# Queries as Strassen block products in a two-layer attention kernel, and norm rows moved to ScalarE

## The chip, the cores and the metric

One core of one Trainium2 chip. The metric is the device time of one execution of the whole program, in microseconds (us); lower is better. PE is TensorE, DVE is VectorE, ACT is ScalarE, POOL is GpSimd, SP issues the DMAs.

## The reference

Four residual blocks act on `x` (4 batches x 256 tokens x 512), each on a layer norm of `x`: a cross attention with 32 heads of 128, 4 key/value heads, keys from 64 context tokens and the 256 tokens themselves; a dense layer with routed LoRA; a second cross attention to the context alone; a gated feed-forward layer. All is float32.

```python
x = x + _L0_xattn_ref(_layernorm(x), ctx, Wq, Wk, Wv, Wo)   # q = latents @ Wq, softmax(q k^T) v, @ Wo
x = x + _L0_ffn_ref(_layernorm(x), ...)                     # base + top-2 LoRA
x = x + _L1_xattn_ref(_layernorm(x), ctx, ...)
x = x + _L1_ffn_ref(_layernorm(x), ...)
```

## The kernel before

Each float32 product is made of three matmuls on values split in a rounded part (`hi`) and a remainder (`lo`): hi x hi, lo x hi, hi x lo (`product`, lines 1765 to 1767). So every value that PE reads is split first: ACT or POOL writes the rounded part, DVE or POOL subtracts it.

The first attention runs 64 steps: 16 pairs of heads, 4 batches each. A step `t` of each engine has four units `u` = 0..3 (a head and half a batch) and works on several stages at once: queries for step `t`, scores, maximum and exponential of `s = t - 2`, transposes of the probabilities of `s - 1`, PV of `s - 2`, output projection of `s - 4`. The order on each engine is written out by hand in its `step`; engines meet only at semaphores, which count, and each engine works strictly in order. Steps run in loops of 8 (`UNROLL`), so `k` is `t` modulo 8 and `k % 4` the place of a step in its pair.

In a unit PE does scores (3 matmuls of 320 columns), three transposes (line 1869), in units 0 and 2 half of a query block (6 matmuls of 512 columns, accumulated in `psQ`), in units 1 to 3 a third of PV, in units 1 and 3 half of the projection. DVE takes the negated maximum (line 1371), the remainders of O (1385), of the transposed probabilities (1394) and of the queries (1380), adds projections into `xres` (1365), and last in a unit writes the reciprocal `rinv` of the *preceding* unit (1402). ACT copies rounded parts (961 queries, 968 O, 974 probabilities) and takes exponentials (982). POOL waits for `rinv` of a unit and normalises its probabilities in two instructions (711, 715); ahead of these, in some steps, it splits the weights of the next pair: `split_wq` (682, 685; 512 wide, one of two slots each) and `split_wo` (692, 694; 1024 wide). PE transposes a step's probabilities in the next step and waits for POOL's count then.

After the last step come the second norm (`ln_stats`, `ln_std` on ACT, `ln_scale` and `ln_apply` on DVE, line 1316), the router, the dense layer, the third norm in the same way, then the second attention (POOL's `folded` and others). The fourth norm takes its rows on ACT (`ln_rows`, line 903). The feed-forward layer already uses block products: seven instead of eight, with sums of weight blocks on POOL (`combine`, lines 809 to 814, 256 wide).

Of the kernel before, what the change touches and what calls it, by code (L numbers as in the profile page):

```python
# [25 lines left out]
P = 128  # L26
# [34 lines left out]
def build(nc, x, ctxT, wq0, wk0, wv0, wo0, wbT, bb, rl, lbT, wq1T, wkv1, bkv, wo1, bo,  # L61
          gateT, upT, downT, gs, us, ds, out):
    with ExitStack() as ctx:
# [113 lines left out]
        spare = flat[:, 0:512]  # L177
        held = [[xn[:, 2 * w + n, :] for n in range(2)] for w in range(2)]
# [50 lines left out]
        vcscr0 = nc.dram_tensor("vcscr0", (KV0 // 2, S2, B, 2, 2, HD), F32).ap()  # L229
        kscr1 = nc.dram_tensor("kscr1", (KV1, P, 2, B, S2), F32).ap()  # L230
# [4 lines left out]
        const_in, b1_in = sem("const_in"), sem("b1_in")  # L235
# [42 lines left out]
        class AttentionSems:  # L278
            def __init__(self, n):
# [7 lines left out]

                self.wo_sum, self.wo_added = sem(f"a{n}_wo_sum"), sem(f"a{n}_wo_added")
# [42 lines left out]
        bias_hi, bias_lo, bias_rows = sem("bias_hi"), sem("bias_lo"), sem("bias_rows")  # L331
        f1_in = [[sem(f"f1_in{w}{r}") for r in range(2)] for w in range(2)]
# [73 lines left out]
        def _(sp):  # L406
# [22 lines left out]
            def const_loads():  # L429
# [4 lines left out]
                sp.dma_start(rl_raw[:], rl).then_inc(const_in, 16)  # L434
# [29 lines left out]
            def load_wq(p, j):  # L464
                wait(sp, a.wq_split[j], p)
                sp.dma_start(wq_raw[:, j, :], wq0[2 * p + j]).then_inc(a.wq_in[j], 16)
# [11 lines left out]
            def load_v(hp, hh, b):  # L478
# [5 lines left out]
                for z in range(2):  # L484
                    sp.dma_start(V[S2 * z:S2 * z + S2, b, KT - 1, 0, :].bitcast(F32),
                                 vcscr0[hp, :, b, z, hh, :]).then_inc(a.v_in[b], 16)

# [53 lines left out]
            for dp in range(1, PPG):  # L541
                load_wq(dp + 1, 0)
                load_wq(dp + 1, 1)
                load_wo(dp + 1)
            group(0, 1, False)
            group(1, 0, False)
            group(1, 1, True)
# [7 lines left out]
            sp.wait_ge(bias_lo, 1)  # L555
            sp.wait_ge(consts, 2)
            for n in range(2):
                for z in range(2):
                    sp.dma_start(brow[z:z + 1, n, :].bitcast(F32),
                                 bias_hl[n:n + 1, z, :].bitcast(F32)).then_inc(bias_rows, 16)  # L560

            def folded_loads():
# [5 lines left out]
                def step(i, k):  # L568
# [20 lines left out]
                    if k % B == 2 and (not known or 1 <= g <= KV1):  # L589

                        if not known or g >= 3:
                            sp.wait_ge(a.vw, 8 * g - 14)
                        par = (k // B + 1) % 2
# [6 lines left out]
                sp.wait_ge(a0.wq_split[0], PAIRS)  # L600
                sp.wait_ge(a0.wq_split[1], PAIRS)
# [11 lines left out]
            folded_loads()  # L613
            sp.dma_start(ds_bc[:], ds.partition_broadcast(P)).then_inc(const_in, 16)
# [42 lines left out]
        def _(pool):  # L657
            pool.memset(ident[:], 0.0).then_inc(consts, 1)
            pool.memset(brow[:].bitcast(F32), 0.0).then_inc(consts, 1)
# [15 lines left out]
            def attention():  # L675
# [12 lines left out]
                def split_wo(p, par):  # L688
                    pool.wait_ge(a.wo_in, 16 * (p + 1))
                    wait(pool, a.wo_sum, 2 * B * (p - 1))  # L690
                    settled(pool)
                    pool.tensor_scalar(wo[:, 0, par], wo_raw[:], 1.0, 1.0, ALU.mult, ALU.mult).then_inc(a.wo_hi, 1)
                    pool.wait_ge(a.wo_hi, p + 1)
                    pool.tensor_tensor(wo[:, 1, par], wo_raw[:], wo[:, 0, par], ALU.subtract).then_inc(a.wo_split, 1)

                def step(i, k):
                    t = UNROLL * i + k
                    s, ks = t - 2, (k - 2) % UNROLL
                    live = not isinstance(t, int) or 0 <= s < STEPS
                    if k % 4 == 3 and not (isinstance(t, int) and t + 1 >= STEPS):  # L700
                        split_wq(2 * i + (k + 1) // 4, 0)
                    if k % 4 == 0 and not (isinstance(t, int) and t >= STEPS):
                        split_wq(2 * i + k // 4, 1)
                    if k % 4 == 2 and not (isinstance(t, int) and t >= STEPS):
                        split_wo(2 * i + k // 4, (k // 4) % 2)
                    if live:
                        for u in range(UNITS):
# [8 lines left out]
                                               1.0, ALU.mult, ALU.mult).then_inc(a.norm, 1)  # L716

                for t in range(-1, UNROLL - 1):
                    step(t // UNROLL, t % UNROLL)
                with pool.Fori(0, STEPS // UNROLL - 1) as i:  # L720
# [3 lines left out]
                for t in range(STEPS - 1, STEPS + 2):  # L724
                    step(t // UNROLL, t % UNROLL)

            attention()

            def folded():
# [45 lines left out]
                pool.wait_ge(a0.q, STEPS)  # L775
# [13 lines left out]
            def scale_dn(n):  # L789
                pool.wait_ge(f1_dn_float, n + 1)  # L790
                if n == 0:
                    pool.wait_ge(const_in, 16 * 6)
# [56 lines left out]
        def _(act):  # L849
# [39 lines left out]
            def ln_std(q, b):  # L889

                act.wait_ge(ln_var, B * q + b + 1)
                if q == 0 and b == 0:
                    act.wait_ge(consts, 3)
# [3 lines left out]
            def ln_rows(q, b):  # L897

                act.wait_ge(ln_shift, b + 1)
                for tt in range(TPB * b, TPB * b + TPB):  # L900
                    if tt >= 4:
                        act.wait_ge(ln_T_done, NT * q + tt - 3)
                    act.activation(xn[:, tt % 4, :], xres[:, tt, :], ACT.Identity, bias=shift[:, tt:tt + 1],
# [35 lines left out]
            def attention():  # L939
                a, nkt, keys = a0, KT, KEYS  # L940

                def step(i, k):
# [6 lines left out]

                    for u in range(UNITS):  # L950
                        if u == 3 and live(t):
# [39 lines left out]
                act.wait_ge(const_in, 16 * 5)  # L991
                act.activation(bias_hl[:, 0, :], bias_raw, ACT.Copy).then_inc(bias_hi, 1)
                with act.Fori(1, STEPS // UNROLL) as i:
# [10 lines left out]
            ln_std(1, 0)  # L1004
            ln_std(1, 1)
            ln_hi(1, 0)
            act.activation(rlw[:, 0, :], rl_raw[:], ACT.Copy).then_inc(f0_hi, 1)
            ln_std(1, 2)
            ln_hi(1, 1)
# [1279 lines left out]
```

## Time and profile before

| | us |
|---|---|
| median of 3 runs (1369.78 to 1371.28) | 1370.27 |
| the profiled execution | 1367.06 |
| its span, first to last instruction | 1365.3 |
| PE busy | 1321.0 (97%) |
| DVE / ACT / POOL busy | 906.0 / 734.3 / 633.0 |

The span is what the trace shows; the execution's time has some 1.8 us around it. A busy time counts each instruction's whole duration, and instructions of PE and DVE overlap their successors, so rates are read from the distance between starts. "Idle before" in a row is how long the engine had nothing to do just before that instruction, with what ended it.

### The profile page before, as it was taken

The page shows a single profiled execution, that of the slowest core. Times are in us where ns is not written, and L with a number is a line of the kernel's source. Part 1 is how long each engine was busy: PE and PEld are TensorE (multiplying, and loading weights), DVE is VectorE, ACT ScalarE, POOL GpSimd, SP SyncE. Part 2 cuts the span into 40 slices and gives each one's busy share as a digit, 9 for nine tenths or more (in the row PEclk, how much of TensorE's full clock was granted, in tenths as well). Part 3 has the DMA queues.
Part 4 walks back from the last instruction along what each step waited for, and adds up shares of the span by engine and source line. Part 5 has one row for each costly group of instructions (what it writes and reads, how often), then busy time and mean ns, then how long its engine had stood idle before and what let it go on. Part 6 is the DMA issues. An engine that isn't in the chain of part 4 may idle for free. (4 is left out here: it accounts for less than half of the span.)

```text
span 1365.3 us, 24787 instructions
## 1 busy us (share of the span) xinstructions
PE 1321.0 (97%) x7320; PEld 1149.5 (84%) x7320; DVE 906.0 (66%) x1910; ACT 734.3 (54%) x1990; POOL 633.0 (46%) x944
## 2 busy tenths in 40 slices
PE   7989999999999999999999897999999998899999
PEld 6889888888888888888888687999999986688887
DVE  6436666666666666666666766777877777776675
ACT  6556545554554545455445334777777776644541
POOL 2204554445545445544454114866666522455442
PEclk9999999999999999999999999999999999999999
DMA  7783101211012101121000102322222110121101
GB/s 245 239 254 120 32 24 39 67 42 31 31 33 71 35 31 31 33 86 35 15 15 0 51 28 74 90 82 82 75 79 81 58 47 32 55 70 47 46 31 62
DMA packets 73277, 88.60 MB, mean 65 GB/s; under 512 B 14210, under 2 KB 44930, under 8 KB 73092
## 3 DMA queue, kind: packets, MB, share of 16 engines
q1 hardware_dynamic: 73220, 87.91, 20.5%
q8 instruction: 28, 0.46, 0.1%
q14 instruction: 29, 0.24, 0.1%
HBM read 71.10 MB, written 16.78 MB: 64 GB/s over the span
## 5 line engine op out<-in xcount | busy, mean ns | idle before, releaser
L1765 PE MATMUL bank<-arena 128*128 128x512 f32 (+2 forms) x1024 | 371.9, 363 | 6.3 <-issue 2.4
L1767 PE MATMUL bank<-arena 128*128 128x512 f32 (+2 forms) x1024 | 366.3, 358 | 0.0
L1766 PE MATMUL bank<-arena 128*128 128x512 f32 (+2 forms) x1024 | 365.5, 357 | 0.0
L1371 DVE TENSOR_REDUCE negmax<-bank 128x1 f32<-128x320 f32 x256 | 125.8, 491 | 215.4 <-PE bank L1767 215.4
L974 ACT ACTIVATE arena<-bank 128x384 fp32r<-128x384 f32 x256 | 126.1, 493 | 239.3 <-PE bank L1869 239.0
L1765 PEld LDWEIGHTS bank<-arena 128*128 128x128 f32 x1024 | 193.5, 189 | 44.3 <-issue 6.5
L711 POOL TENSOR_SCALAR prob<-prob,rinv 128x64 f32<-128x64 f32 x256 | 81.6, 319 | 321.0 <-DVE rinv L1402 321.0
L1766 PEld LDWEIGHTS bank<-arena 128*128 128x128 f32 x1024 | 193.7, 189 | 34.8
L1767 PEld LDWEIGHTS bank<-arena 128*128 128x128 f32 x1024 | 193.4, 189 | 26.3
L1765 PE MATMUL bank<-xnT_hi,arena 128*128 128x512 f32 x392 | 164.8, 420 | 6.0 <-DVE kv_val L1624 2.5
L1394 DVE TENSOR_TENSOR arena<-bank,arena 128x384 fp32r<-128x384 f32 x256 | 141.0, 551 | 23.9 <-ACT arena L974 23.9
L715 POOL TENSOR_SCALAR prob<-prob,rinv 128x320 f32<-128x320 f32 x256 | 136.6, 533 | 43.2 <-POOL prob L711 43.2
L1767 PE MATMUL bank<-xnT_lo,arena 128*128 128x512 f32 x392 | 154.7, 395 | 0.0
L1766 PE MATMUL bank<-xnT_hi,arena 128*128 128x512 f32 x392 | 154.6, 394 | 0.0
L982 ACT ACTIVATE prob<-bank,negmax 128x320 f32<-128x320 f32 x256 | 134.0, 523 | 3.7 <-DVE negmax L1371 3.6
L1869 PE MATMUL bank<-ident,prob 128*128 128x128 f32 x768 | 125.0, 271 | 0.0
L1765 PE MATMUL bank<-arena,xnT_hi 128*128 128x256 f32 (+1 forms) x384 | 114.6, 298 | 8.3 <-ACT kv_val L883 5.4
L1766 PE MATMUL bank<-arena,xnT_lo 128*128 128x256 f32 (+1 forms) x384 | 113.8, 296 | 0.0
L1767 PE MATMUL bank<-arena,xnT_hi 128*128 128x256 f32 (+1 forms) x384 | 113.8, 296 | 0.0
L1050 ACT ACTIVATE prob<-bank,negmax 128x64 f32<-128x64 f32 x256 | 76.5, 324 | 49.9 <-DVE negmax L1504 49.6
L1869 PEld LDWEIGHTS bank<-ident,prob 128*128 128x128 f32 x768 | 99.6, 141 | 1.8
L1064 ACT ACTIVATE arena<-bank 64x512 fp32r<-64x512 f32 x128 | 76.0, 594 | 29.8 <-PE bank L1767 27.5
(201 smaller groups left out, 2620.0 us busy)
## 6 DMA issues: line engine op xcount, KB each, us to landing
wo_raw<-wo SPq DMA_DIRECT2D x24, 512.0 KB, 3.5
wq_wide<-wq1T SPq DMA_DIRECT2D x32, 256.5 KB, 2.7
wq_wide<-wq SPq DMA_DIRECT2D x32, 256.0 KB, 2.7
vscr<-arena SPq DMA_DIRECT2D x24, 256.0 KB, 3.3
arena<-kscr SPq DMA_DIRECT2D x24, 256.0 KB, 3.4
kscr<-arena SPq DMA_DIRECT2D x8, 512.0 KB, 3.0
arena<-vscr SPq DMA_DIRECT2D x16, 256.0 KB, 3.2
kv_val<-wo SPq DMA_DIRECT2D x8, 512.0 KB, 3.6
```

Source lines behind the costliest of these rows:

```text
L711: pool.tensor_scalar(prob[:, r, keys:keys + S2], prob[:, r, keys - S2:keys], rinv[:, r, 0:1], 1.0, ALU.mult, ALU.mult).then_inc(a.norm, 1)
L715: pool.tensor_scalar(prob[:, r, 0:keys], prob[:, r, 0:keys], rinv[:, r, 0:1], 1.0, ALU.mult, ALU.mult).then_inc(a.norm, 1)
L974: act.activation(PT[:, 0, (k - 3) % 2, 0:nkt, u * P:(u + 1) * P], psT[u % 2][:, 0:nkt * P].rearrange("p (t q) -> p t q", t=nkt), ACT.Copy) ...
L982: act.activation(prob[:, r, 0:keys], psS[u % 2][:, 0:keys], ACT.Exp, bias=negmax[:, r, 0:1], accum_out=rowsum[:, r, 0:1]).then_inc(a.exp, 1)
L1050: act.activation(prob1[:, r, to * S2:to * S2 + S2], psS[u][:, h * S2:h * S2 + S2], ACT.Exp, bias=negmax[:, r, h:h + 1], accum_out=rowsum[: ...
L1064: act.activation(vw_place(0, k, hh, half), vw_banks(s)[hh][S2 * half:S2 * half + S2, :], ACT.Copy).then_inc(a.vw_hi, 1)
L1371: dve.tensor_reduce(negmax[:, r, 0:1], psS[u % 2][:, 0:keys], AX, ALU.max, negate=True).then_inc(a.negmax, 1)
L1394: dve.tensor_tensor(PT[:, 1, (k - 3) % 2, 0:nkt, cols], psT[u % 2][:, 0:nkt * P].rearrange("p (t q) -> p t q", t=nkt), PT[:, 0, (k - 3) % ...
L1765: pe.matmul(dst, wT[0], mv_[0], start=first, stop=False)
L1766: pe.matmul(dst, wT[1], mv_[0], start=False, stop=False)
L1767: return pe.matmul(dst, wT[0], mv_[1], start=False, stop=last)
L1869: last = pe.transpose(psT[u % 2][:, kt * P:(kt + 1) * P], prob[:, r, kt * P:(kt + 1) * P], ident[:])
```

## The change

The queries of pairs 4 to 15 (`BLOCKED = 4`) are made by Strassen's products in Winograd's form. The two heads' weights are four blocks of the hidden dimension's halves by the two heads (256 columns each, a11 to a22), the normalised tokens four blocks of hidden halves by token halves. Seven products of 6 matmuls of 512 columns take the place of eight.

- POOL's `split_wq` goes for these pairs. It makes four weight sums (`sum_weights`) and seven split factors of 256 columns (`split_factor`), one or two pieces after each unit's normalisation (`between`); `split_wo` is cut into three such pieces.
- PE does one block product in each of units 0 and 2 of the pair's first three steps, and the first product in unit 3 of the step before (`k % 4 == 3`), which has no other. Each waits for its factor by count.
- ACT copies product 1 to SBUF, DVE adds the others up in SBUF (`block_sums`, seven instructions), then the queries are split from SBUF (`query_hi`, `query_lo`).
- Token sums T1 to T4 are made and split once in steps 4 to 15 on DVE and ACT.
- O has one buffer instead of two, and the projection is of `s - 3`.
- The rows of the second and third norm are written by ACT (`ln_rows`) with a shift from DVE.
- The bias rows go through DRAM in one DMA each way; `rl_raw` is loaded late, since its room holds a token sum; the first V1 of the second attention is loaded at `t == 1` instead of `t == 6`.

```diff
 POOL
+def split_factor(p, n, slot, src, free):
+    m = 7 * (p - BLOCKED) + n
+    pool.wait_ge(a.q, free)
+    settled(pool)
+    pool.tensor_scalar(factor[:, 0, slot, :], src, 1.0, 1.0, ALU.mult, ALU.mult).then_inc(a.factor_hi, 1)
+    pool.wait_ge(a.factor_hi, m)
+    pool.tensor_tensor(factor[:, 1, slot, :], src, factor[:, 0, slot, :], ALU.subtract).then_inc(a.factor, 1)
+def sum_weights(p, part):
...
+    if part == 0:
...
+        pool.tensor_tensor(s1, a21, a22, ALU.add).then_inc(a.w_sum, 1)
+        pool.tensor_tensor(s3, a11, a21, ALU.subtract).then_inc(a.w_sum, 1)
+    else:
+        pool.wait_ge(a.w_sum, m + 1)
+        pool.tensor_tensor(s2, s1, a11, ALU.subtract).then_inc(a.w_sum, 1)
+        pool.wait_ge(a.w_sum, m + 3)
+        pool.tensor_tensor(s4, a12, s2, ALU.subtract).then_inc(a.w_sum, 1)
+def between(u):
+    if k % 4 == 2 and not (known and t >= STEPS):
+        p = 2 * i + k // 4
+        if u == 0:
+            split_wo(p, (k // 4) % 2, 0)
+        if u in (1, 2):
+            split_wo(p, (k // 4) % 2, u)
+        if u == 3 and not (known and t + 2 >= STEPS):
+            pool.wait_ge(a.wq_in[0], 16 * (p + 2))
+            split_factor(p + 1, 1, 0, a11, products(p + 1, -2))
+    if k % 4 == 3 and not (known and t + 1 >= STEPS):
+        p = 2 * i + (k + 1) // 4
+        begins = known and p == BLOCKED
+        if u < 2:
+            sum_weights(p, u)
+        if u == 2:
+            if begins:
+                split_factor(p, 1, 0, a11, 4 * BLOCKED - 1)
+            else:
+                split_factor(p, 2, 1, a12, products(p, -1))
+        if u == 3:
+            if begins:
+                split_factor(p, 2, 1, a12, 4 * BLOCKED - 1)
+            else:
+                split_factor(p, 3, 2, wsum[1], products(p, 0))
+    if k % 4 == 0 and not (known and t >= STEPS):
...
+        if u == 0 and known and t == 4 * BLOCKED:
+            split_factor(p, 3, 2, wsum[1], 4 * BLOCKED)
+        if u == 0:
+            split_factor(p, 4, 3, wsum[2], products(p, 0))
+        if u == 2:
+            split_factor(p, 5, 0, a22, products(p, 1))
...
 for u in range(UNITS):
     if live:
         ... wait for rinv, normalise (as before)
+    if blocked:
+        between(u)
 PE
+def block_product(p, n, bank_, slot, tokens):
+    pe.wait_ge(a.factor, 7 * (p - BLOCKED) + n)
+    for d in range(2):
+        done = product(bank_[:], hl(factor, slot, slice(d * HD, (d + 1) * HD)),
+                       [t_[:, d] for t_ in tokens], d == 0, d == 1)
+    done.then_inc(a.q, 1)
+def block_products(u):
...
+    if k % 4 == 3 and u == 3 and not (known and t == STEPS - 1):
...
+        block_product(p, 1, psQ[0], 0, b11)
+    if k % 4 == 0 and u == 0:
+        pe.wait_ge(a.q_lo, 4 * p)
+        block_product(p, 2, psQ[1], 1, b21)
+    if k % 4 == 0 and u == 2:
...
+        block_product(p, 3, psQ[0], 2, T2)
...
-        if u % 2 and live(s - 4):
+        if u % 2 and live(s - 3):
 DVE, in a unit after the maximum
+def block_sums(u):
+    if k % 4 == 0 and u == 1:
...
+        dve.tensor_tensor(c_sum, psQ[1][:], u_sum[0], ALU.add).then_inc(a.block_sum, 1)
...
+    if k % 4 == 2 and u == 0:
+        query_lo(p, 1, 1, 0, c_sum)
+    if k % 4 == 2 and u == 1:
...
+        dve.tensor_tensor(u_sum[1], psQ[1][:], u_sum[1], ALU.add).then_inc(a.block_sum, 1)
+        dve.tensor_tensor(u_sum[0], psQ[1][:], u_sum[0], ALU.add).then_inc(a.block_sum, 1)
+    if k % 4 == 2 and u == 3:
+        query_lo(p, 2, 1, 1, u_sum[1])
...
+    if k % 4 == 3 and u == 1:
+        query_lo(p, 3, 0, 1, u_sum[0])
 ACT
-                            wait(act, a.wo_sum, 2 * (s - 4))
-                            act.activation(O[:, 0, (k - 5) % 2, :], psO[:], ACT.Copy).then_inc(a.o_hi, 1)
+                            wait(act, a.wo_sum, 2 * (s - 3))
+                            act.activation(O[:, 0, 0, :], psO[:], ACT.Copy).then_inc(a.o_hi, 1)
```

## Rows read from the trace of the kernel before

**Rows 1.** The page's busy times: us (share of the span) xinstructions.

```profile
PE 1321.0 (97%) x7320; PEld 1149.5 (84%) x7320; DVE 906.0 (66%) x1910; ACT 734.3 (54%) x1990; POOL 633.0 (46%) x944
```

**Rows 2.** Busy us by stretch: length, PE, PEld, DVE, ACT, POOL, clock.

```profile
259.60:760.00 500.40, 499.27 (x2683) 432.60 (x2682) 314.93 (x775) 250.69 (x676) 245.78 (x455) 1.00 0.12 35
```

**Rows 3.** Order on PE in one step: start us, us, engine, line, tiles.

```profile
300.74 0.49 PE L1869 MATMUL bank<-ident,prob 128*128 128x128 f32 x3
...
301.53 0.40 PE L1765 MATMUL bank<-arena 128*128 128x512 f32 x1
...
302.91 0.30 PE L1765 MATMUL bank<-arena 128*128 128x320 f32 x1
...
303.35 0.49 PE L1869 MATMUL bank<-ident,prob 128*128 128x128 f32 x3
303.59 0.48 PE L1765 MATMUL bank<-xnT_hi,arena 128*128 128x512 f32 x1
...
305.50 0.49 PE L1869 MATMUL bank<-ident,prob 128*128 128x128 f32 x3
...
308.33 0.49 PE L1869 MATMUL bank<-ident,prob 128*128 128x128 f32 x3
...
311.17 0.49 PE L1869 MATMUL bank<-ident,prob 128*128 128x128 f32 x3
```

**Rows 4.** Order on DVE and POOL in that step's unit 0.

```profile
304.55 0.68 DVE L1365 TENSOR_TENSOR xres<-bank,xres 128x512 f32<-128x512 f32 x1
...
305.15 0.55 DVE L1394 TENSOR_TENSOR arena<-bank,arena 128x384 fp32r<-128x384 f32 x1
...
305.61 0.15 DVE L1402 RECIPROCAL rinv<-rowsum 128x1 f32<-128x1 f32 x1
...
305.93 0.32 POOL L711 TENSOR_SCALAR prob<-prob,rinv 128x64 f32<-128x64 f32 x1 [2.19 <-DVE rinv L1402]
...
306.92 1.04 POOL L692 TENSOR_SCALAR arena<-wo_raw 128x1024 fp32r<-128x1024 f32 x1
...
308.05 2.41 POOL L694 TENSOR_TENSOR arena<-wo_raw,arena 128x1024 fp32r<-128x1024 f32 x1
```

**Rows 5.** Groups by line and shape: busy us, mean ns, idle before.

```profile
L682 POOL TENSOR_SCALAR arena<-wq_wide 128x512 fp32r<-128x512 f32 x32 | 19.8, 617 | 36.8 <-DMA wq_wide<-wq 36.3
...
L1316 DVE TENSOR_SCALAR xn<-xres,mv,rstd 128x512 f32<-128x512 f32 x16 | 8.4, 565 | 0.3
...
L903 ACT ACTIVATE xn<-xres,shift,rstd 128x512 f32<-128x512 f32 x8 | 6.1, 808 | 3.6 <-DVE shift L1305 3.6
```

**Rows 6.** Order on POOL in the feed-forward layer: its weight sums.

```profile
1192.19 1.20 POOL L810 TENSOR_TENSOR prob<-prob 128x256 f32<-128x256 f32 x1
...
1208.56 0.73 POOL L810 TENSOR_TENSOR prob<-prob 128x256 f32<-128x256 f32 x1
1209.26 0.73 POOL L812 TENSOR_TENSOR prob<-prob 128x256 f32<-128x256 f32 x1
1210.07 0.74 POOL L814 TENSOR_TENSOR prob<-prob 128x256 f32<-128x256 f32 x1
```

**Rows 7.** Order on POOL and DVE in an early step.

```profile
118.92 0.56 POOL L711 TENSOR_SCALAR prob<-prob,rinv 128x64 f32<-128x64 f32 x1
118.93 0.44 DVE L1275 TENSOR_TENSOR arena<-kv_val,arena 128x256 fp32r<-128x256 f32 x1
```

**Rows 8.** Order on PE where it waited, later in the program.

```profile
852.23 0.47 PE L1765 MATMUL bank<-arena 128*128 128x512 f32 x1 [1.89 <-DMA arena<-vscr]
...
1170.37 0.51 PE L1765 MATMUL bank<-xnT_hi,arena 128*128 128x512 f32 x1 [2.37 <-DVE arena L1609]
```

**Rows 9.** Busy us by stretch around these waits, columns as in rows 2.

```profile
852.00:858.00 6.00, 5.77 (x30) 5.43 (x30) 3.69 (x6) 3.07 (x9) 5.83 (x7) 0.72 0.16 44
...
1162.00:1170.00 8.00, 5.93 (x24) 4.35 (x24) 7.41 (x10) 7.94 (x13) 1.54 (x1) 1.00 0.21 67
...
1170.00:1175.00 5.00, 4.63 (x13) 3.70 (x14) 3.99 (x3) 2.06 (x5) 4.81 (x4) 0.66 0.00 0
```

More of the change, by code:

```diff
@@ L177, in build, with products @@
         spare = flat[:, 0:512]
+        factor = wq.rearrange("p z j c -> p z (j c)").rearrange("p z (s c) -> p z s c", s=4)
+        wsum = [flat[:, CW * m:CW * m + CW] for m in range(4)]
+        u_sum = [kv_val[:, n, :] for n in range(2)]
+        c_sum = bb_bc[:]
+        t1_sum, t2_sum, t3_sum = token_sum[0], u_sum, c_sum
+        st_r = stage1.rearrange("p z r c -> p z (r c)").rearrange("p z (d t) -> p z d t", d=2)
+        first, second = slice(0, 512), slice(512, 1024)
+        T1 = [t_[:, 0:2, second] for t_ in (xnT_hi, xnT_lo)]
+        T2 = [t_[:].rearrange("p d t -> p (d t)").rearrange("p (d t) -> p d t", d=2) for t_ in (cT_hi, cT_lo)]
+        T3 = [brow[:], O[:, :, 1, :]]
+        T4 = [st_r[:, z] for z in range(2)]
+        BLOCKED = 4
+        def products(p, n):
+            return 4 * BLOCKED + 7 * (p - BLOCKED) + n
+        Q_DONE = products(PAIRS, 0)
         held = [[xn[:, 2 * w + n, :] for n in range(2)] for w in range(2)]
@@ new lines, in sum_weights @@
+                def sum_weights(p, part):
+                    m = 4 * (p - BLOCKED)
+                    a11, a12, a21, a22 = [wq_raw[:, j, CW * d:CW * d + CW] for j in range(2) for d in range(2)]
+                    s1, s2, s3, s4 = wsum
+                    if part == 0:
+                        pool.wait_ge(a.wq_in[1], 16 * (p + 1))
+                        if isinstance(p, int) and p == BLOCKED:
+                            pool.wait_ge(a.wq_in[0], 16 * (p + 1))
+                        wait(pool, a.factor, 7 * (p - BLOCKED))
+                        pool.tensor_tensor(s1, a21, a22, ALU.add).then_inc(a.w_sum, 1)
[5 more added lines that the diff above has]
+                        pool.tensor_tensor(s4, a12, s2, ALU.subtract).then_inc(a.w_sum, 1)
@@ L698, in step @@
                     s, ks = t - 2, (k - 2) % UNROLL
-                    live = not isinstance(t, int) or 0 <= s < STEPS
-                    if k % 4 == 3 and not (isinstance(t, int) and t + 1 >= STEPS):
+                    known = isinstance(t, int)
+                    live = not known or 0 <= s < STEPS
+                    blocked = not known or 4 * BLOCKED - 1 <= t < STEPS
+                    a11, a12, _, a22 = [wq_raw[:, j, CW * d:CW * d + CW] for j in range(2) for d in range(2)]
+                    if k % 4 == 3 and known and t + 1 < 4 * BLOCKED:
@@ L708, in step @@
+                    for u in range(UNITS):
+                        if live:
                             r = (UNITS * ks + u) % RING
@@ L1030, in _ @@
             ln_std(2, 0)
+            ln_rows(2, 0)
             ln_std(2, 1)
+            ln_rows(2, 1)
             ln_std(2, 2)
             ln_hi(2, 0)
+            ln_rows(2, 2)
             ln_std(2, 3)
@@ L1363, in add @@
                         wait(dve, a.wo_added, m)
-                        row = xres[:, TPB * (kw % 4) + tau, :]
-                        dve.tensor_tensor(row, wo_bank(m, known)[0][:], row, ALU.add).then_inc(a.wo_added, 1)
+                        row_ = xres[:, TPB * (kw % 4) + tau, :]
+                        dve.tensor_tensor(row_, wo_bank(m, known)[0][:], row_, ALU.add).then_inc(a.wo_added, 1)
+                    blocked, p = (not known or 4 * BLOCKED <= t < STEPS), 2 * i + k // 4
+                    done = 7 * (p - BLOCKED)
@@ L1854, in step @@
                             if u % 2 == 0:
-                                pe.wait_ge(a.q_lo, s - b % 2 + j + 1)
+                                late = b >= 2 and not (known and s < 4 * BLOCKED)
+                                pe.wait_ge(a.q_lo, s - b + 4 if late else s - b % 2 + j + 1)
                             wait(pe, a.exp, n - 1)
```

305 lines of the change are left out of this document (240 added, 65 removed).

## The prediction, made before the changed kernel was run

> **What bounds the kernel now.** I read the page's busy shares first, then the busy times by stretch, then the order of instructions inside one step, then the groups by line, and last the stretches where TensorE waited. TensorE (PE) is busy 97% of the span [rows 1]. In the steady part of the first attention it is busy 499.27 of 500.40 us [rows 2]: its instructions alone set the time there. POOL is busy only 245.78 us of the same stretch, DVE 314.93, so on average both have room; the question is where in a step their work falls.
>
> One step of PE has four units, each of scores and then transposes, followed by pieces of queries, PV and output projection. The transposes start at 300.74, 303.35, 305.50, 308.33, 311.17 us [rows 3]: units 3, 0, 1, 2 last 2.61, 2.15, 2.83, 2.84 us, a step 10.43, the four steps of a head pair 41.7. Six matmuls of 512 columns stand between 301.53 and 302.91 us [rows 3], 0.23 us each, 1.38 a group. In unit 0 the query product starts 0.24 us after the transposes [rows 3].
>
> **What Strassen removes.** A pair has 48 query matmuls (4 blocks x 4 slices x 3); seven products of 6 are 42. Twelve pairs save 72 x 0.23 = 16.6 us, 1.38 a pair. All of it lies on PE, so it counts in full if nobody else is late.
>
> **What it gives POOL.** Before, POOL's splits of the next pair have a whole step. Now the seven factors are made one after another between the normalisations, and PE waits for each by count. The fullest place is the last step of a pair (k = 3), where POOL adds four weight sums, and PE at the same time has lost two query groups. I count from PE's first transposes in that step. PE's transposes then come at 0, 0.77 (2.15 - 1.38), 3.60, 5.06 (2.84 - 1.38 later) and 9.05 (2.61 + 1.38 later), and product 2, in unit 0 of the next step, would start at 9.29.
>
> POOL's road to factor 2 starts with the normalisation of unit 3 of the step before. Its reciprocal comes from DVE in unit 0: transposes at 303.35, reciprocal at 305.61, POOL's first instruction at 305.93, 2.58 us [rows 3, 4]. ScalarE's copy of O now waits for the step before to leave O (one buffer instead of two), at most a tenth later by this order; I take 2.6. Then, in order on POOL: normalisation, factor 1, normalisation, two sums, normalisation, two dependent sums, normalisation, factor 2.
> - a normalisation: 305.93 to 306.92, 0.99 us [rows 4], four of them 3.96
> - a factor: the 512-wide rounding takes 0.617, the 1024-wide 1.04 [rows 4, 5], so 256 columns about 0.40; then 0.09 us to the subtraction (306.92 + 1.04 to 308.05) and 0.70 for it, the spacing of 256-wide two-input work (1208.56 to 1209.26) [rows 4, 6]: 1.19, two of them 2.38
> - sums: 0.70 each, 0.81 where the next one waits for it (1209.26 to 1210.07) [rows 6]: 1.40 + 1.51
>
> Sum 9.25, factor 2 ready at 11.85 instead of 9.29: PE stands 2.6 us. POOL is free when it begins: in the step before, the output weights are split in three pieces (1.13, 1.28, 1.28), the last about 0.3 us ahead of this normalisation. One more thing: the third remainder of the queries (`query_lo`) now reads two operands in SBUF and falls into that first normalisation. The row shows what such a DVE instruction does: 0.56 us where this POOL instruction otherwise takes 0.32, from the moment a two-SBUF-input subtraction starts on DVE [rows 4, 7]. That adds 0.24, so I take **2.8 us a pair**. Bounds: with 0.32 us rounding and no collision 2.4; with the rounding at the 0.617 of 512 columns [rows 5] and two sums at the slow row's 1.20 [rows 6], about 4.2.
>
> The Trainium skill (SBUF — State Buffer, Who interferes with whom) says that a DVE instruction with two SBUF inputs contends with a POOL instruction that reads SBUF, whereas one with a PSUM input does not. By the rule the wait is 2.8, without it 2.6; the pair of rows agrees with the rule.
>
> Eleven pairs: 11 x (2.8 - 1.38) = +15.6 us. The first blocked pair (steps 15 and 16) has another order. At step 15 the old queries still run, so transposes come at 0, 2.15, 4.98, 7.82. Factor 1 follows the normalisation of unit 2, which cannot start before 7.82 + 1.98 (2.58 less one 0.60 us DVE instruction, 304.55 to 305.15 [rows 4]) and is ready at 9.8 + 0.99 + 1.19 = 12.0; product 1 wants it at 8.06: 3.9 us. Factor 2 follows the normalisation of unit 3, released only by the next step's unit 0: PE gets there (product 1, PV 0.46, projection 1.38, scores 0.44) at 15.65, factor 2 at 15.65 + 2.58 + 2.18 = 20.4 against 15.9: 4.5. Factor 3 likewise 1.1. Together 9.5 - 1.38 = +8.1 us.
>
> **What the waits do to the clock.** After PE waited 1.89 us (at 852.23) and 2.37 us (at 1170.37) the granted clock over 6 us (852 to 858) and 5 us (1170 to 1175) was 0.72 and 0.66 [rows 8, 9]: (1 - 0.72) x 6 = 1.7 us of work lost each, at the lower of the two levels. Between, in 1162 to 1170, PE was idle 2.07 of 8 us and the clock stayed 1.00 [rows 9]. So a wait of 2 us or more is followed by a fall in two of three cases here. The new kernel has 13 such waits (11, and two in the first pair): 13 x 2/3 x 1.7 = +14.7 us, between 0 and 22, and what follows each wait is PE-bound, so it counts.
>
> The Trainium skill (TensorE: Matmul & The Clock Gate, HAM oscillation) describes a loop in which each round's wait sends the array back to the lower level and each round pays again. By it rival 3 would come true, 1413; no row here shows such a loop.
>
> **The rest.** DVE gets seven sums a pair at 0.60 spacing; its fullest step (k = 2) has five extra instructions, 3.0 us on 63% of 10.43, 9.6 in all: it fits, and what it delays are reciprocals for POOL, which is not late in that step. ScalarE gets one copy a pair. Of the new waits outside POOL: ScalarE's `query_hi` waits for a sum of DVE, and behind it stand the copy of the transposed probabilities and the exponential of that unit, which PE wants two units later (over 4 us, for some 1.9 us of instructions); DVE's `query_lo` waits for `query_hi`, with the same copy's remainder behind it; POOL's factors wait for a product that freed their slot at least two units before. Each at 0; if a cover goes, the price is rival 4's. The token sums add 26 DVE instructions of 0.60 (15.6 us) to ten early steps of which DVE has a third free; 0 to 15.6, I take +1. The projection one step earlier shifts the same matmuls from the end to the fill: 0. Norm rows: DVE loses 8 x 0.565 us in the first of the two norms, where it is the busiest engine, and ScalarE gains 8 x 0.808 [rows 5]; between -4.5 and +1.9, I take -2 for both norms. The early load of V1 removes the 1.89 us wait for it [rows 8]: -2. The SP queue: weight loads wait for factors 2 and 5 in place of the splits, two steps ahead of their use; the bias rows go through DRAM far ahead of theirs; both 0.
>
> **Sum**: -16.6 saved is inside the first two; +15.6 + 8.1 + 14.7 + 1 - 2 - 2 = +35.4 us. The profiled execution took 1367.06 us, its span 1365.3; the sum gives 1402.5 for it. The median of the runs is 3.2 higher, so 1370.3 + 35.4 = **1406 us**.
>
> **Rivals.**
> 1. The waits come, the clock does not fall: +20.7, 1391 us. For: 1162 to 1170. Against: 852 and 1170.
> 2. POOL keeps up, on the other side: factor 2 is there at 9.3. -16.6 - 3 = 1351 us. It needs a road of 6.7 us in place of 9.25; it is faster than before as long as the waits of all pairs stay under 20 us, 1.7 a pair, a road of 8.4. For: POOL is idle half the stretch. Against: four normalisations alone are 4.0, and POOL is in order. A wait between (road 7.5 to 8.7) gives 1360 to 1383.
> 3. The clock falls at every wait, as it did at two of the three: 13 x 1.7 = 22, 1413 us. Against: 1162 to 1170.
> 4. DVE falls behind as well in k = 2 and scores wait for exponentials: a unit late by 1 us in each pair adds 12 to 16, over 1420. Against: 9.6 of 10.43.
>
> **How the numbers follow.** Forecast (waits, falls at some two thirds) 0.50, rival 1 0.15, rival 2 0.12, between 0.06, rival 3 0.12, rival 4 0.05. The range 1372 to 1420 leaves out rival 2, part of the between and rival 4, just under 0.2; the likeliest one's own is 1394 to 1412, its width that of the falls. A change of 0.2% (2.7 us) is about what can be told from none: slower 0.82, within 0.03, faster 0.15.
>
> **What would show it.** PE waits about 2.8 us at the start of the second block product of each pair, released by POOL's subtraction of a factor, and two waits of about 4 us in steps 15 and 16; POOL has no idle time from the third to the last normalisation of k = 3; a pair takes 43.1 us, or 44.8 with a fall; the granted clock shows falls in slices 7 to 22, where it shows none now. A pair of 40.3 us would prove me wrong; so would waits on DVE in place of POOL, or POOL instructions much shorter at 256 columns than 0.40 and 0.70.

## The result and the profile after

The changed kernel took 1426.56 us (median of 4 runs, 1424.88 to 1428.96), the kernel before 1370.78 beside it (1369.78 to 1371.79): ratio 1.041, 95% interval 1.039 to 1.0426. The forecast was 1406 (1372 to 1420): slower as forecast, but 20 us more than the likeliest case and 6.6 beyond the range.

The page of the kernel after, first lines [rows 1 are those of before]: PE is busy 93% of the span instead of 97%, and no other engine comes near it.

```profile
span 1424.1 us, 24867 instructions
...
PE 1324.5 (93%) x7248; PEld 1146.3 (80%) x7248; DVE 975.9 (69%) x2012; ACT 753.1 (53%) x2026; POOL 735.6 (52%) x1124
...
PEclk9999999899999999999999989899999999999999
```

PE's busy time is 3.5 us above [rows 1] with 72 instructions fewer. Part of that is the lower clock, at which a matmul takes longer. Part is the waits themselves: in a pair at full clock PE is busy 41.1 us (below), where the busy time of [rows 2] less the products saved gives 40.2. PE's waits by releaser (total, count, longest):

```profile
PE bank L2039 <- POOL arena L749: 35.0, 14, 4.6
PE bank L2080 <- DVE xnT_lo L1493: 15.9, 6, 5.3
...
PE bank L2039 <- DVE arena L1663: 6.2, 11, 0.6
PE bank L2330 <- POOL prob L869: 3.1, 1, 3.1
```

The first row is the forecast mechanism: 14 waits for a factor, three in the first blocked pair and eleven at product 2. The other three rows were not in the forecast; the second, of the norms, had 7.4 us in five waits in the kernel before. The stretches of the first blocked pair, of three pairs, and of one fall of the clock, columns as in [rows 2]:

```profile
246.70:253.60 6.90, 5.72 (x14) 4.54 (x15) 0.00 (x0) 0.60 (x1) 0.95 (x2) 0.51 0.00 0
257.00:263.80 6.80, 4.71 (x14) 3.99 (x15) 0.94 (x2) 0.31 (x1) 1.79 (x4) 0.50 0.28 87
...
348.39:391.64 43.25, 40.80 (x219) 35.11 (x218) 29.88 (x72) 21.06 (x57) 28.77 (x54) 1.00 0.08 24
391.64:436.01 44.37, 41.10 (x218) 35.15 (x218) 31.03 (x72) 20.95 (x57) 28.32 (x54) 1.00 0.08 24
436.01:480.31 44.30, 41.09 (x218) 35.15 (x218) 31.03 (x72) 20.95 (x57) 28.26 (x54) 1.00 0.23 68
...
520.00:532.00 12.00, 9.71 (x44) 8.01 (x44) 5.26 (x14) 4.60 (x14) 8.12 (x16) 0.86 0.09 24
```

Nine of the eleven pairs behind the first take 44.3 to 44.4 us, the one with the fall 45.7, and only one 43.25, near the forecast's 43.1; before it was four steps of 10.43 [rows 3], 41.7. The order on PE in k = 3 of one pair, which answers to [rows 3]:

```profile
425.05 0.49 PE L2183 MATMUL bank<-ident,prob 128*128 128x128 f32 x3
426.10 0.39 PE L2039 MATMUL bank<-arena 128*128 128x320 f32 x1 [0.56 <-DVE arena L1663]
426.62 0.49 PE L2183 MATMUL bank<-ident,prob 128*128 128x128 f32 x3
427.47 0.47 PE L2039 MATMUL bank<-arena 128*128 128x512 f32 x1 [0.36 <-issue]
...
430.07 0.49 PE L2183 MATMUL bank<-ident,prob 128*128 128x128 f32 x3
...
431.53 0.49 PE L2183 MATMUL bank<-ident,prob 128*128 128x128 f32 x3
...
435.52 0.49 PE L2183 MATMUL bank<-ident,prob 128*128 128x128 f32 x3
438.30 0.50 PE L2039 MATMUL bank<-xnT_hi,arena 128*128 128x512 f32 x1 [2.29 <-POOL arena L749]
```

The same time on POOL [rows 4, 6 have the prices] and on DVE:

```profile
423.05 1.29 POOL L736 TENSOR_TENSOR arena<-wo_raw,arena 128x512 fp32r<-128x512 f32 x1
...
428.67 0.32 POOL L830 TENSOR_SCALAR prob<-prob,rinv 128x64 f32<-128x64 f32 x1 [0.19 <-DVE rinv L1671]
429.15 0.78 POOL L834 TENSOR_SCALAR prob<-prob,rinv 128x320 f32<-128x320 f32 x1 [0.17 <-POOL prob L830]
429.90 0.40 POOL L747 TENSOR_SCALAR arena<-wq_wide 128x256 fp32r<-128x256 f32 x1
430.39 0.74 POOL L749 TENSOR_TENSOR arena<-wq_wide,arena 128x256 fp32r<-128x256 f32 x1
...
437.03 0.41 POOL L747 TENSOR_SCALAR arena<-wq_wide 128x256 fp32r<-128x256 f32 x1
437.52 0.72 POOL L749 TENSOR_TENSOR arena<-wq_wide,arena 128x256 fp32r<-128x256 f32 x1
```

```profile
423.05 1.83 DVE L1544 TENSOR_TENSOR arena<-kv_val,arena 128x512 fp32r<-128x512 f32 x1
...
428.34 0.15 DVE L1671 RECIPROCAL rinv<-rowsum 128x1 f32<-128x1 f32 x1
428.41 0.47 DVE L1639 TENSOR_REDUCE negmax<-bank 128x1 f32<-128x320 f32 x1
428.80 0.72 DVE L1544 TENSOR_TENSOR arena<-kv_val,arena 128x512 fp32r<-128x512 f32 x1
```

The transposes stand at 0, 1.57, 5.02, 6.48 and 10.47 us after 425.05, where the forecast had 0, 0.77, 3.60, 5.06 and 9.05; product 2 starts at 13.25 where it had 11.85 to 12.1. POOL's road, 428.67 to 438.24, is 9.57 us (forecast 9.49 with the collision), without a pause, its pieces as priced: 0.40 and 0.74 for a factor, 0.78 for the normalisation that meets DVE. But it starts 3.62 us after the transposes and not 2.6, and PE itself has lost two short waits in unit 1. Most of both comes from one DVE instruction: the third remainder of a pair's queries takes 1.83 us at 423.05, the fourth 0.72 at 428.80. The third begins together with POOL's two-input subtraction of the output weights, 1.29 us long, and ends 0.54 us after it. Eleven of the twelve pairs have it so. In the pair of 43.25 us DVE begins 0.05 us ahead, and POOL is the one that is stretched:

```profile
379.76 0.68 DVE L1544 TENSOR_TENSOR arena<-kv_val,arena 128x512 fp32r<-128x512 f32 x1
...
379.81 1.80 POOL L736 TENSOR_TENSOR arena<-wo_raw,arena 128x512 fp32r<-128x512 f32 x1
```

The second short wait (427.47, PV) is only in part from there: an experiment below takes the collision away, and 0.26 us of the 0.36 stay. The order shows what it is likely to be: PV writes the bank that DVE's remainder of O reads just before it, and that remainder waits for ScalarE's copy of O, which stands behind the copy of the fourth query block.

One more difference lies ahead of the first blocked pair. Transposes of one unit in two successive steps, first of this kernel, then of the kernel before:

```profile
130.69 0.49 PE L2183 MATMUL bank<-ident,prob 128*128 128x128 f32 x3
...
141.12 0.49 PE L2183 MATMUL bank<-ident,prob 128*128 128x128 f32 x3
```

```profile
128.83 0.49 PE L1869 MATMUL bank<-ident,prob 128*128 128x128 f32 x3
...
136.52 0.49 PE L1869 MATMUL bank<-ident,prob 128*128 128x128 f32 x3
```

This step takes 10.43 us in place of 7.69, since it has the projection already. The end does not give that back: from the first transposes of the last step to the end of the span the kernel before takes 608.3 us, and the kernels below that have the rows on DVE take 608.3 to 612.5.

How to read the waits: the wait at 438.30 is shown as 2.29 us, but the product starts 2.78 us after the transposes instead of 0.24 [rows 3], so it costs 2.54. The shown end of an instruction on PE runs past the start of the next; each wait costs about a quarter of a microsecond more than it shows.

### The profile page after: what moved, and what is told of

Its sections match the earlier page's. It is cut to its first block and busy times, and to the rows that moved or that the text cites. A ratio compares the mean times of both kernels' runs of the same rounds, so it can differ in the third digit from the quotient of the medians.

```text
span 1424.1 us, 24867 instructions
## 1 busy us (share of the span) xinstructions
PE 1324.5 (93%) x7248; PEld 1146.3 (80%) x7248; DVE 975.9 (69%) x2012; ACT 753.1 (53%) x2026; POOL 735.6 (52%) x1124
## 5 line engine op out<-in xcount | busy, mean ns | idle before, releaser
L2039 PE MATMUL bank<-arena 128*128 128x512 f32 (+2 forms) x1048 | 386.1, 368 | 15.1 <-issue 6.6
L2041 PE MATMUL bank<-arena 128*128 128x512 f32 (+2 forms) x1072 | 386.1, 360 | 0.0
L2040 PE MATMUL bank<-arena 128*128 128x512 f32 (+2 forms) x1048 | 376.2, 359 | 0.0
L2039 PEld LDWEIGHTS bank<-arena 128*128 128x128 f32 x1048 | 199.5, 190 | 58.1 <-issue 20.1
L2040 PEld LDWEIGHTS bank<-arena 128*128 128x128 f32 x1048 | 199.6, 190 | 34.2
L2041 PEld LDWEIGHTS bank<-arena 128*128 128x128 f32 x1072 | 203.5, 190 | 28.5
L830 POOL TENSOR_SCALAR prob<-prob,rinv 128x64 f32<-128x64 f32 x256 | 87.4, 341 | 262.3 <-DVE rinv L1671 262.0
L834 POOL TENSOR_SCALAR prob<-prob,rinv 128x320 f32<-128x320 f32 x256 | 145.7, 569 | 42.5 <-POOL prob L830 42.1
L2039 PE MATMUL bank<-xnT_hi,arena 128*128 128x512 f32 x296 | 125.3, 423 | 40.4 <-POOL arena L749 34.4
L2041 PE MATMUL bank<-xnT_lo,arena 128*128 128x512 f32 x296 | 118.2, 399 | 0.0
L2040 PE MATMUL bank<-xnT_hi,arena 128*128 128x512 f32 x296 | 117.9, 398 | 0.0
L2039 PEld LDWEIGHTS bank<-xnT_hi,arena 128*128 128x128 f32 x296 | 56.8, 192 | 54.7 <-POOL arena L749 27.4
```

Source lines behind the costliest of these rows:

```text
L830: pool.tensor_scalar(prob[:, r, keys:keys + S2], prob[:, r, keys - S2:keys], rinv[:, r, 0:1], 1.0, ALU.mult, ALU.mult).then_inc(a.norm, 1)
L834: pool.tensor_scalar(prob[:, r, 0:keys], prob[:, r, 0:keys], rinv[:, r, 0:1], 1.0, ALU.mult, ALU.mult).then_inc(a.norm, 1)
L2039: pe.matmul(dst, wT[0], mv_[0], start=first, stop=False)
L2040: pe.matmul(dst, wT[1], mv_[0], start=False, stop=False)
L2041: return pe.matmul(dst, wT[0], mv_[1], start=False, stop=last)
```

## The experiments

Theory A has five parts: POOL's order of work (not its load) makes the wait at product 2; the collision of DVE's remainder with POOL delays the unit before it; the first pair's preparation is late and the clock falls behind it; the norm rows cost time on ScalarE; the early V1 load returns as another wait. The rivals are that DVE's or POOL's load is the bound, or that falls of the clock carry most of it.

**Norm rows alone.** The kernel before, with `ln_scale` for `ln_apply` and `ln_rows` on ScalarE in norms 2 and 3:

```diff
+            ln_rows(1, 0)
             ln_std(1, 1)
+            ln_rows(1, 1)
             ln_hi(1, 0)
...
-            ln_apply(1, 2)
+            ln_scale(1, 2)
```

> The kernel before, with the rows of the second and third norm on ScalarE and nothing else changed. Theory A (ScalarE's order is the cost: a pair of rows waits for DVE's shift, and behind the rows stand the copies that PE needs next): 1377 to 1382 us, slower by 7 to 11, most of it at the second norm, where PE's waits grow. Rival (the prediction's term: DVE is relieved, ScalarE has room): 1368 to 1369 us. Third: it is hidden, 1371 us.

Measured 1378.92 us, ratio 1.006 (1.0043 to 1.0077): +8.2 us, as theory A, most of it at the second norm. ScalarE there, start and us:

```profile
781.29 1.52 ACT L906 ACTIVATE xn<-xres,shift,rstd 128x512 f32<-128x512 f32 x2 [2.93 <-DVE shift L1316]
782.71 1.06 ACT L913 ACTIVATE xnT_hi<-bank 128x512 fp32r<-128x512 f32 x2
```

PE at the blocks' transposes:

```profile
784.15 1.60 PE L1817 MATMUL bank<-ident,xn 128*128 128x128 f32 x8 [2.54 <-DVE xnT_lo L1334]
...
797.27 1.94 PE L1817 MATMUL bank<-ident,xn 128*128 128x128 f32 x8 [4.26 <-DVE xnT_lo L1334]
```

The stretch of 20 us, first of this kernel, then of the kernel before, 3 us earlier as its attention ended earlier:

```profile
780.00:800.00 20.00, 12.28 (x61) 10.76 (x60) 10.07 (x25) 11.50 (x21) 6.30 (x9) 0.71 0.21 67
```

```profile
777.00:797.00 20.00, 16.41 (x118) 15.13 (x117) 15.48 (x30) 10.25 (x21) 6.47 (x9) 0.91 0.24 67
```

DVE lost 4.5 us of work (8 x 0.565 [rows 5]) and nothing was won by it: a block now goes from DVE to ScalarE, back to DVE, and to ScalarE again before PE has it, the copy at 782.71 stands behind rows that waited 2.93 us for the shift, PE waits 2.54 and 4.26 us, and around these waits the clock is 0.71 instead of 0.91: at most 4 of the 8 us ((0.91 - 0.71) x 20, an upper bound, as part of the falls passes while PE waits).

**Norm rows taken back.** The changed kernel with `ln_apply` on DVE for these two norms:

```diff
-            ln_rows(1, 0)
...
-            ln_scale(1, 2)
+            ln_apply(1, 2)
```

> The changed kernel with the norm rows back on DVE. Theory A: 1415 to 1419 us, 8 to 11 less than the changed kernel's 1426.6. Rival (the later start of the second norm comes from the end of the attention and not from the rows): 1426 to 1429 us.

Measured 1418.58 us, ratio 1.0356 (1.0338 to 1.0373): 8.0 less than the changed kernel. The same 8 us from the other side.

**Rows on ScalarE, in another order.** The kernel of the first experiment with two lines exchanged twice:

```diff
-            ln_rows(1, 1)
             ln_hi(1, 0)
+            ln_rows(1, 1)
```

> The kernel before with the norm rows on ScalarE, but in the second norm the copy of a transposed block stands ahead of the next block's rows in ScalarE's order. If ScalarE's order is the cost (the copy stood 2.6 to 2.9 us behind rows that waited for DVE's shift): 1371 to 1374 us. If the place is the cost (DVE to ScalarE to DVE to ScalarE in place of DVE alone, whatever the order): 1376 to 1379 us, as with the rows in their first order.

Measured 1375.35 us, ratio 1.0046 (1.0031 to 1.006), +5.7 on the before of its call (1369.69) against +8.2: between the two expectations, and the intervals overlap. The copy is early again, and PE still waits 3.78 us at the last blocks. How much is order and how much is place stays open.

**Factor 2 ahead of the sums.** The changed kernel; the load of the weights then waits for factor 3, since the sums still read them:

```diff
-                            if u < 2:
+                            if begins and u < 2:
                                 sum_weights(p, u)
-                            if u == 2:
...
-                                    split_factor(p, 2, 1, a12, products(p, -1))
...
+                            if not begins and u == 0:
+                                split_factor(p, 2, 1, a12, products(p, -1))
+                            if not begins and u in (1, 2):
+                                sum_weights(p, u - 1)
```

> The changed kernel with POOL making factor 2 ahead of the four weight sums (factor 1, factor 2, sums, sums, factor 3); the first blocked pair keeps its order. Theory A (PE's wait at product 2 is POOL's order of work, not its load): the 2.3 us wait at product 2 goes, a pair takes 41.2 to 42.0 us instead of 44.3, 1391 to 1400 us in all. Rival 1 (POOL's work as a whole, or DVE, is the bound, and the wait moves to product 3 or to another unit): a pair stays at 44 us, 1420 to 1427 us.

Measured 1396.8 us, ratio 1.019 (1.0173 to 1.0207): 29.8 less than the changed kernel, with the same instructions. Waits of PE from 270 to 790 us, and then one pair:

```profile
PE bank L2040 <- issue: 6.6, 13, 1.8
PE bank L2040 <- DVE arena L1664: 6.1, 11, 0.6
```

```profile
461.16:502.90 41.74, 40.83 (x218) 35.12 (x218) 30.95 (x72) 20.94 (x58) 28.20 (x54) 1.00 0.20 57
```

No wait for a factor is left after the first pair; a pair takes 41.74 us. It was POOL's order. What remains of the pair are the two short waits in unit 1, shown as DVE and as issue.

**Output weights' pieces earlier.** The changed kernel, the three pieces moved to units 1 and 3 of k = 1 and unit 0 of k = 2:

```diff
                         if k % 4 == 2 and not (known and t >= STEPS):
...
                             if u == 0:
-                                split_wo(p, (k // 4) % 2, 0)
-                            if u in (1, 2):
-                                split_wo(p, (k // 4) % 2, u)
+                                split_wo(p, (k // 4) % 2, 2)
...
                         if k % 4 == 1 and not (known and t >= STEPS):
...
+                            if u == 1:
+                                split_wo(p, (k // 4) % 2, 0)
...
+                            if u == 3:
+                                split_wo(p, (k // 4) % 2, 1)
```

> The changed kernel with the three pieces of the output weights' split moved from units 0, 1, 2 of k = 2 to k = 1 (units 1, 3) and k = 2 (unit 0), so that no 512-wide two-input subtraction of POOL runs when DVE makes the third remainder of the queries. Theory A (that DVE instruction, stretched from 0.7 to 1.8 us by POOL's, delays the unit): it takes 0.7 us again, the waits of 0.56 and 0.36 us in unit 1 of k = 3 go, the wait at product 2 grows from 2.3 to about 2.8 us, a pair takes 43.1 us, 1412 to 1417 us in all. Rival (the delay is DVE's load in k = 2, not the collision): a pair stays at 44.3 us, 1425 to 1428 us.

Measured 1423.07 us, ratio 1.0382 (1.0365 to 1.0399): 3.5 less, where 10 to 15 were expected. DVE's remainders from 300 to 760 us, PE's waits from 270 to 800, and two pairs, a fence each:

```profile
L1546 DVE TENSOR_TENSOR arena<-kv_val,arena 128x512 fp32r<-128x512 f32 x20 | 16.0, 800 | 0.0
```

```profile
PE bank L2041 <- POOL arena L749: 25.1, 11, 2.4
```

```profile
388.65:433.63 44.98, 42.47 (x218) 36.39 (x218) 30.33 (x72) 20.92 (x57) 27.84 (x54) 0.96 0.09 23
478.46:521.83 43.37, 40.85 (x218) 35.12 (x218) 30.22 (x72) 20.92 (x57) 28.01 (x54) 1.00 0.13 39
```

The third remainder is short again, 0.93 us in nearly all pairs in place of 1.84 (third and fourth together: mean 0.80 in place of 1.22), and the waits on DVE are gone. Of the second short wait 0.26 us stay. A pair at full clock takes 43.2 to 43.4 us, a little above the 43.1 expected. But six of the eleven pairs now have a fall of the clock and take 44.7 to 45.0 us, against one of eleven in the changed kernel, though the wait at product 2 is as long (2.26). So the mechanism was right, and its gain was given back by the clock; why the falls came with this spacing of the same waits is open. The wait did not grow to 2.8 us: POOL starts 2.7 us after the transposes and needs 9.54, as forecast, but PE is half a microsecond late itself in unit 1 (a stall that the last experiments follow).

**Both, and the rows on DVE.** The three edits above in one kernel, of which two lines stand here for the rest:

```diff
-                            if u < 2:
...
+                            if not begins and u in (1, 2):
...
-                ln_scale(2, b)
+                ln_apply(2, b)
```

> The changed kernel with factor 2 first, the output weights' pieces earlier and the norm rows on DVE, the three edits together; the first blocked pair as it was. Theory A: no wait at product 2 and none in unit 1 of k = 3, so a pair takes 40.4 to 40.8 us (PE's own instructions), no fall of the clock between pairs, and the three gains add: 1373 to 1378 us. Rival (the waits and the falls of the clock stand in for one another, or DVE is the next bound at 41.5 us a pair): 1383 to 1390 us.

Measured 1379.91 us, ratio 1.0068 (1.0051 to 1.0085): 2 above the range of A, 3 below the rival's. A pair takes 40.82 us with no fall; the three edits together give 46.6 us of the 49 to 54 expected. The pair is 0.5 us above the 40.3 that the forecast's durations give (41.7 - 1.38); PE stalls in unit 1 of k = 3.

**First pair earlier.** As before, and the first blocked pair's sums go to step 13, its factors to units 0, 1 and 3 of step 15:

```diff
+                        if known and t == 4 * BLOCKED - 3 and u >= 2:
+                            sum_weights(BLOCKED, u - 2)
...
                             if begins and u < 2:
-                                sum_weights(p, u)
+                                split_factor(p, 1 + u, u, (a11, a12)[u], 4 * BLOCKED - 1)
```

> The kernel of the run before with the first blocked pair prepared earlier: its four weight sums in step 13, factors 1 and 2 in units 0 and 1 of step 15, factor 3 in unit 3. Theory A: the waits of 4.6, 4.4 and 0.6 to 0.9 us go, and with them the two falls of the clock behind them (3.4 us each): 15 to 18 us less, 1356 to 1361 us. Rival (only the waits go, the clock falls elsewhere, or step 13 to 15 is too full on POOL and a wait of 3 us stays): 1363 to 1370 us.

Measured 1363.54 us, ratio 0.9963 (0.9951 to 0.9975): 16.4 less than the run before, A's 15 to 18; the total lies in the rival's range, as the run before was 2 us above A's. PE's waits from 230 to 750 us, and a pair:

```profile
PE bank L2030 <- issue: 2.8, 10, 0.3
PE bank L2030 <- POOL prob L832: 0.5, 1, 0.5
```

```profile
442.35:483.21 40.86, 40.58 (x220) 35.08 (x218) 30.18 (x72) 20.95 (x58) 28.11 (x54) 1.00 0.18 54
```

The waits of 4.6, 4.4 and 0.6 us went, and the two falls at them. Of the 16.4 us, 14.2 lie in steps 15 and 16 of the two profiled executions. This kernel is 6 us faster than the one before the change.

**V1 alone.** The kernel before, with the first load of V1 issued at `t == 1`:

```diff
-                    if k % B == 2 and (not known or 1 <= g <= KV1):
+                    if k % B == 2 and (not known or 2 <= g <= KV1) or known and t == 1:
```

> The kernel before with the first load of V1 a step earlier and nothing else. The prediction's term (the 1.9 us wait for that load goes and nothing takes its place): 1368.5 to 1369.2 us. Rival (the next wait, on POOL's normalisation, takes its place): 1370.3 to 1371.2 us.

Measured 1372.49 us, ratio 1.0016 (1.0005 to 1.0026): no gain, and 1.3 us above the rival's range. PE, and then POOL at the same time:

```profile
861.68 1.12 PE L2015 MATMUL bank<-ident,prob 128*128 128x128 f32 x4 [3.53 <-POOL prob L747]
```

```profile
858.14 2.34 POOL L775 TENSOR_TENSOR arena<-kv_val,arena 128x1024 fp32r<-128x1024 f32 x1
860.44 1.19 POOL L747 TENSOR_TENSOR prob<-prob,rinv 128x256 f32<-128x256 f32 x2
```

The same transposes stood at 858.07 in the kernel before, and everything here is 3.6 us later already (the wait for norm 3 ends at 838.64 and 842.27; the delay is there before the first attention's first transposes): they start at the same time. The 1.89 us wait [rows 8] only stood ahead of a later wait for POOL, which splits output weights ahead of the normalisation. The changed kernel has this wait too, 3.1 us.

**O first.** The kernel with all four repairs; in unit 0 of k = 3 ScalarE copies O ahead of the fourth query block, and DVE takes O's remainder ahead of the maximum:

```diff
+                        if u == 0 and k % 4 == 3 and blocked and live(s - 3):
+                            o_lo()
                         if live(s):
                             dve.wait_ge(a.scores, UNITS * s + u + 1)
```

> The kernel with all four repairs (factor 2 first, pieces earlier, rows on DVE, first pair earlier), and in unit 0 of k = 3 ScalarE copies O ahead of the fourth query block, and DVE takes O's remainder ahead of the maximum. Theory A (the stall of 0.28 us at PV in unit 1 of k = 3 costs 0.5 us from start to start, since PE's shown ends run past the next start): a pair takes 40.3 to 40.4 us instead of 40.8, 1357 to 1360 us. Rival (the maximum comes 0.6 us later and the stall moves to the scores): a pair stays at 40.8 us, 1362 to 1365 us.

Measured 1363.77 us, ratio 0.996 (0.9946 to 0.9974), no change. PE shows no idle time any more, but the pair still takes 40.8 us; the wait is found in the weight loads:

```profile
443.99 0.19 PEld L2036 LDWEIGHTS bank<-arena 128*128 128x128 f32 x1 [0.45 <-DVE xres L1526]
```

The pair and the total are the rival's, its mechanism is not: PV starts 0.34 us earlier, but the projection, three matmuls later, waits for DVE's addition to the residual, which ends no earlier than it did.

**O first, V1 late.** The same with V1's load in its old place:

```diff
-                    if k % B == 2 and (not known or 2 <= g <= KV1) or known and t == 1:
+                    if k % B == 2 and (not known or 1 <= g <= KV1):
```

> The kernel of the run before with the first load of V1 where it stood in the kernel before the change. If the early load only turns a wait of 1.9 us into one of 3.5 us on POOL and a fall of the clock: 1 to 3 us less than the run before. If it is worth its 1.9 us: 2 us more.

Measured 1363.5 us, ratio 0.996 (0.9946 to 0.9974): no difference, and neither expectation. V1's place is worth nothing that can be told here.

**The addition first as well.**

```diff
                         if u == 0 and k % 4 == 3 and blocked and live(s - 3):
                             o_lo()
+                            if live(s - 4):
+                                add(s - 4, k - 6, 1)
```

> The kernel with O first (all four repairs, O's copy and remainder ahead in unit 0 of k = 3), and there DVE also does the addition to the residual ahead of the maximum, since the weight load of the projection in unit 1 stood 0.45 us waiting for that addition. Theory A (the pair's last stall is that wait): unit 1 of k = 3 takes 2.83 us instead of 3.28, a pair 40.35 instead of 40.8 us, 1357 to 1360 us. Rival (the maximum, 0.6 us later again, makes ScalarE's exponential late and the stall moves to the next scores): a pair stays at 40.8 us, 1362 to 1365 us.

Measured 1363.18 us (1359.25 to 1364.44), ratio 0.996 (0.9946 to 0.9973). A pair in the profiled execution, itself 1359.25 us, takes 40.65 us, halfway to the 40.35; the median is the rival's.

## Why the prediction was wrong, by its steps

| term | forecast us | measured us | from |
|---|---|---|---|
| wait at product 2 less products saved, 11 pairs | +15.6 | +17 | (43.25 - 41.7) x 11, in it 0.3 a pair of PE's stall in unit 1 |
| stretched remainder on DVE | 0 | +11.5 | (44.3 - 43.25) x 11 of the 12 pairs |
| first blocked pair | +8.1 | +8.5 | 16.5 longer in steps 15 and 16, less 5.2 of falls, less 1.4 of product 1 and 1.4 saved later |
| falls of the clock | +14.7 | +6.6 | 2.8 + 2.4 + 1.4 |
| norm rows | -2 | +8 | first and second experiment |
| early V1 load | -2 | 0 to +3 | V1 alone, V1 late |
| token sums | +1 | 0 to +0.5 | steps 6 to 14 as long as before, step 4 by 0.5 longer |
| projection one step earlier | 0 | +2.7 | 10.43 - 7.69 |
| sum | +35.4 | +54 to +58 | 55.8 by the medians |

A fall costs half of the time that PE works at the lower level, and two of them began while PE still waited: PE was busy 5.72 and 4.71 us in their stretches, which makes 2.8 and 2.4. The third is 45.7 less 44.3.

**Right.** The wait at product 2, its place, releaser and road: 9.57 us for 9.49. The first pair's three waits: 4.6, 4.4, 0.6 for 3.9, 4.5, 1.1, nearly the same sum. Rival 2 named what would undo it, a shorter road; the order of POOL's work was the way to that. The size of the wait, 2.54 for 2.8, owes something to luck: POOL began 1.0 us later than forecast, PE came 1.4 us later, and the two shifts nearly cancel.

**Wrong: "Each at 0".** The step that put DVE's new remainders and copies at nothing failed. It named `query_lo` "with the same copy's remainder behind it", and that is what happens: the scores at 426.10 wait for the copy's remainder (line 1663), which stands behind the third remainder of the queries. The prediction saw one remainder meet POOL's normalisation and gave 0.24 us for what it does to POOL [rows 7]; that one is the fourth, at 428.80, and POOL's 0.78 in place of 0.53 is that price. It did not place the third, and it did not price the other direction: what a 1.29 us subtraction of POOL does to DVE. The shortfall there, 1.05 us a pair, is what rival 4 was for (scores late by 1 us because DVE falls behind in k = 2), but for another reason than DVE's load: with the pieces moved it has the same instructions, and PE no wait on it. The Trainium skill (SBUF — State Buffer, Who interferes with whom) calls the shared ports an exclusive lock: whoever issues first keeps them for the whole instruction and the other is blocked, not slowed. The trace agrees in both orders: 1.83 us is POOL's 1.29 and the 0.54 after it, and where DVE began first POOL took 1.80 and DVE 0.68. The prediction drew on the same section for POOL's side alone.

**Wrong: the norm rows.** The gain was taken from DVE's load in a norm "where it is the busiest engine", without asking what PE waits for. PE waits there on a chain of hand-overs from engine to engine; the rows made it longer, and ScalarE's order put a copy behind a wait.

**Wrong: V1.** A wait was credited in full without asking what PE waits for next. POOL was 3.5 us behind it.

**Wrong: the projection.** That it "shifts the same matmuls from the end to the fill: 0" holds for the matmuls and not for the time: the fill got 2.7 us longer and the end no shorter. What the end waits for in their place was not taken apart.

**Off in size: the clock.** Thirteen waits of 2 us or more had three falls with them, not two of three; those of the first pair cost 2.8 and 2.4 us, not the 1.7 taken from [rows 9]. The two of three itself was a misreading. The 2.07 us that PE is idle in 1162 to 1170 are not a case without a fall: they are the first part of the wait that ends at 1170.37, which has one. The trace of the kernel before does have a case without:

```profile
1162.08 0.50 PE L1765 MATMUL bank<-xnT_hi,arena 128*128 128x512 f32 x1 [2.03 <-DVE kv_val L1624]
```

[rows 9] show the clock at 1.00 behind it. But the same trace has two longer waits, 4.05 us at 84.53 and 3.91 at 838.64, with a granted clock of 0.69 and 0.68 over the five microseconds behind each. So the share of two in three was luck, and by the fuller count of the same trace it would have been higher. Rival 3's loop did not come in this kernel, but came halfway in the kernel with the earlier pieces.

Errors of opposite sign hid each other in part: the falls cost 8 us less than forecast, the collision, the norm rows, V1 and the projection some 26 to 29 more. With the collision alone taken away, the stage behaves as the prediction has it, pairs of 43.3 us and falls in about half of them, and the total is nearly the same.

## What to carry to other kernels

When an engine in order prepares operands for another, first find the shortest gap between two uses and count what stands ahead of that operand: moving one factor ahead of four sums was worth 30 us, with the same work. Price a collision on a shared port for both engines, by what is left of the instruction that began first. Before a wait is credited, look for what the waiting engine would wait for next; a saving on the engine with the most busy time was worth nothing here, where PE's waits are hand-overs from engine to engine.

## What the runs showed of the hardware

- A DVE subtraction with two SBUF inputs that begins together with POOL's 1.29 us two-input subtraction lasts 1.83 us instead of 0.72. Where DVE begins 0.05 us ahead, it lasts 0.68 and POOL's 1.80.
- Waits of 2.3 us on PE once per pair were followed by a fall of the clock in one of eleven pairs where the pair took 44.3 us, and in six of eleven where it took 43.3. Waits of 4.4 and 4.6 us each had 6.8 us at the lower level, 1.2 GHz, with them, which began 2.1 and 1.2 us before PE's next matmul; the same two waits in the kernel with the earlier pieces had 3.4 us each.
- A wait of PE shown as 2.29 us costs 2.54 from start to start, and a wait of 0.45 us in a weight load shows no idle time on PE at all.
